# Two expert-choice stages of an eight-stage network: slot masks with the tile index innermost, probability parts moved to GpSimd, DRAM rows in partition-major order

## The chip, the cores and the metric

One Trainium2 chip, one of its cores. The metric is the device time of one execution of the whole program in microseconds (us). Five engines run their own queues beside each other: TensorE (PE; its weight loads are shown as PEld), VectorE (DVE), ScalarE (ACT), GpSimd (POOL) and SyncE (SP, here only for issuing DMAs). They meet through semaphores.

## The reference

Eight residual sublayers on `x` of 8 x 256 tokens with 128 features. Two of them (the second and the fourth) are the same expert-choice feed-forward layer, and the change is in that layer alone:

```python
xf = x.reshape(n_tok, h)                       # n_tok 2048, h 128
Sm = jax.nn.softmax(xf @ Wr + br, axis=-1)     # 8 experts
G_t, idx_t = jax.lax.top_k(Sm.T, n_tok // 8)   # each expert picks 256 tokens
tokens = xf[idx_t.T]
mid = jax.nn.silu(einsum('keh,ehf->kef', tokens, Wu) + bu)
out = einsum('kef,efh->keh', mid, W_down) + b_down
y = zeros_like(xf).at[idx].add(G[..., None] * out)
```

The layer's input is layer-normalised, and its output is added to `x`. The other six sublayers are four attentions and two token-choice expert layers; nothing in them changes.

## The kernel before, in words

`X`, the residual stream, lies in SBUF as [128 partitions, 16 tiles, 128 features]; token t is row t % 128 of tile t // 128. The function `expert_choice_ffn` runs twice, as stage f0 (about 243 to 383 us of the span) and stage f1 (about 680 to 821 us). Each run has two blocks, and an engine barrier ends each block.

The first block normalises, routes and chooses. `dve_layernorm_all` (L121) and `pool_rstd_all` (L147) work in four chunks of four tiles: DVE takes the statistics, GpSimd raises to the power -1/2 (L151, L153), DVE standardises each tile (L134). After chunk 3's power (the last), GpSimd has nothing more to do in this block. `pe_router` (L156) transposes a chunk (L173), ACT copies it to `zT` (L183), and PE multiplies it by the router weights (L164), in the order transposes of chunk c, routing of chunk c - 1. DVE makes the softmax `prob` (L2195 to L2201). PE transposes `prob` to `V`, which has one partition for each pair of tile and expert. Then 15 rounds of a search find each expert's threshold: DVE counts (L2213), PE sums the counts over an expert's partitions (L2178), DVE decides. The search takes from about 262 to 295 us in f0. After it DVE works out the slot number 1 to 256 of each chosen token (L2266), PE transposes the slots (L2185), and DVE makes `parts` (L2268 to L2272): for each token its tile number, its row number, and its probability as three bf16 numbers that add up to it. `slotT` (L2276), `second` (slot above 128), `place` (slot less 128 for the second half, L2278) and `rows` (L2280, L2281: `parts`, sorted into a first and a second half) follow.

SP meanwhile loads weights and writes two tables of 2048 rows of 512 bytes to DRAM: `x_d`, a copy of `X`, and `z_d`, the normalised rows. In both a token's row number is tile * 128 + partition.

The second block runs the experts. For expert e, `dve_hot` (L2290) compares a row of slot numbers 1 to 128 with the token's `place`, which gives 16 one-hot masks of 128 x 128 in one instruction; `pe_slots` (L2306) uses each mask as the stationary operand of a matmul that moves 10 columns of `rows`, and so picks token numbers and probabilities; `dve_tokens` (L2296 to L2300) copies the sums and makes `token` and `weight`. GpSimd gathers the rows of `z_d` with two indirect DMAs an expert (L2366), PE transposes them (L2314), multiplies up (L2321), ACT applies Silu (L2330), PE multiplies down (L2340), DVE weighs (L2347, L2355), and GpSimd adds the rows to `x_d` with two indirect DMAs an expert (L2377). GpSimd's queue is written by hand: the gathers of experts 0 to 3, then for each expert e its two scatters and the gathers of e + 4; a scatter waits until the scatters of the expert before it have landed. DVE's order: masks and tokens of experts 0 to 3, then for each e the mask of e + 4, the weighing of e, the tokens of e + 4. At the end SP reloads `X` from `x_d` (L2386). Stage a1 after f0 waits for the reload where it first reads `X`; after f1 a block with nothing but SP's wait for it stands (L2530).

Of the kernel before, what the change touches and what calls it, by code (L numbers as in the profile page):

```python
# [7 lines left out]
P = 128  # L8
BATCH, SEQ, DM = 8, 256, 128
TILES = BATCH * SEQ // P  # L10
# [4 lines left out]
ALU = mybir.AluOpType  # L15
# [3 lines left out]
BF16 = mybir.dt.bfloat16  # L19
# [87 lines left out]
CHUNK = 512  # L107
CHUNKS = BATCH * SEQ // CHUNK
CT = CHUNK // P
# [1931 lines left out]
def expert_choice_ffn(nc, stage, X, ident, reloaded, args):  # L2041
# [7 lines left out]
    E = EXPERTS0  # L2049
    with ExitStack() as ctx:  # L2050
        def sb(name, shape, dt=F32):
            return ctx.enter_context(nc.sbuf_tensor(f"{stage}_{name}", shape, dt))

        def ps(name, shape, dt=F32):
# [7 lines left out]
        earlier = sb("earlier", [P, P])  # L2062
        numbers = sb("numbers", [P, TILES, 2])
        iota = sb("iota", [P, P])
        iota_bf = sb("iota_bf", [P, P], BF16)
        wu = sb("wu", [P, E // 2, FF])
        bu = sb("bu", [P, E // 2, len(FT)])
        wd = sb("wd", [P, E, len(FT), DM])
# [3 lines left out]
        prob = sb("prob", [P, TILES, E])  # L2072
# [18 lines left out]
        slot = sb("slot", [P, P])  # L2091
        slotT = sb("slotT", [P, TILES, E])
        second = sb("second", [P, TILES, E])
        place = sb("place", [P, TILES, E], BF16)
        parts = sb("parts", [P, TILES, E, 5], BF16)
        rows = sb("rows", [P, TILES, E, HALVES, 5], BF16)
        rest = sb("rest", [P, TILES, E])
        hot = sb("hot", [P, 2, TILES, P], BF16)
        sums = sb("sums", [P, HALVES, 5])
        token = sb("token", [P, E, HALVES], I32)  # L2100
        weight = sb("weight", [P, E, HALVES])
# [13 lines left out]
        ps_lt = ps_l[:, 0:TILES * E].rearrange("p (n e) -> p n e", e=E)  # L2115
        ps_xa, ps_xb = (t[:].rearrange("p t c -> p (t c)") for t in ps_x)
        S = semaphores(nc, stage, ALL_LN_SEMS + """cleared loaded weights stored step exps shifted_logits probs V
            counted summed bits hot picked sums tokens xg_T xgT up mid down
            weighed y added """ + " ".join(f"gather{i}" for i in range(GATHERS)))


# [7 lines left out]
        SMALL = 7  # L2129

        with nc.Block() as block:
            @block.sync
            def _(sp):
                small = [(wr[:], args["Wr"]), (br[:], row_on_all(args["br"])), (same[:], args["same"]),
                         (earlier[:], args["earlier"]), (numbers[:], args["numbers"]), (iota[:], row_on_all(args["iota"])),
                         (steps_f[:], args["steps"].rearrange("(a r) n -> a r n", a=1).to_broadcast([P, ROUNDS, 3]))]
                for dst, src in small:
                    sp.dma_start(dst, src).then_inc(S["loaded"], 16)
                large = [(bd[:], args["b_down"].rearrange("(a e) n -> a e n", a=1).to_broadcast([P, E, DM]))]
                large += [(wu[:, g, :], args["W_up"][g]) for g in range(E // 2)]  # L2140
                for t, (f, m) in enumerate(FT):
                    large.append((wd[0:m, :, t, :], args["W_down"][:, f:f + m, :].rearrange("e f n -> f e n")))
                    large.append((bu[0:m, :, t:t + 1], args["b_up"][:, f:f + m, :].rearrange("g f a -> f g a")))
                large.append((x_d[:, :].rearrange("(n p) c -> p n c", p=P), X[:]))
                for dst, src in large:
                    with nc.allow_non_contiguous_dma(reason="biases, one value to a partition"):
                        sp.dma_start(dst, src).then_inc(S["weights"], 16)

                for c in range(CHUNKS):
                    sp.wait_ge(S["xn"], c + 1)  # L2150
                    dst = z_d[c * CHUNK:(c + 1) * CHUNK, :].rearrange("(n p) c -> p n c", p=P)
                    sp.dma_start(dst, B["xn"][:, c * CT:(c + 1) * CT, :]).then_inc(S["stored"], 16)
                sp.wait_ge(S["stored"], 16 * CHUNKS)
                sp.wait_ge(S["weights"], 16 * len(large))
                sp.wait_ge(S["loaded"], 16 * len(small))

            @block.gpsimd
            def _(pool):
                nc.gpsimd.memset(B["mhalf"][:], -0.5).then_inc(S["cleared"], 1)
                pool.wait_ge(S["cleared"], 1)  # L2160
                nc.gpsimd.memset(ones[:], 1.0).then_inc(S["cleared"], 1)
                pool_rstd_all(nc, pool, S, B)

            @block.scalar
            def _(act):
# [22 lines left out]
            def _(dve):  # L2188
# [10 lines left out]
                link(nc.vector.tensor_reduce(red[:], prob[:], AX.X, ALU.add))  # L2199
                link(nc.vector.reciprocal(red[:], red[:]))  # L2200
                nc.vector.tensor_tensor(prob[:], prob[:], wide(red), ALU.mult).then_inc(S["probs"], 1)  # L2201
                link(nc.vector.tensor_copy(iota_bf[:], iota[:]))
                dve.wait_ge(S["V"], 1)
                link(nc.vector.tensor_copy(V[:], ps_xa[:, 0:P]))

# [59 lines left out]

                nc.vector.scalar_tensor_tensor(slot[:], run[:], ps_l[:, 2:3], gt[:], ALU.add, ALU.mult).then_inc(S["counted"], 1)  # L2266

                nc.vector.tensor_copy(parts[:, :, :, 0:2], numbers[:, :, None, :].to_broadcast([P, TILES, E, 2]))  # L2268
                link(nc.vector.tensor_copy(parts[:, :, :, 2], prob[:]))
                link(nc.vector.tensor_tensor(rest[:], prob[:], parts[:, :, :, 2], ALU.subtract))  # L2270
                link(nc.vector.tensor_copy(parts[:, :, :, 3], rest[:]))
                link(nc.vector.tensor_tensor(parts[:, :, :, 4], rest[:], parts[:, :, :, 3], ALU.subtract))  # L2272


                dve.wait_ge(S["V"], 2)
                link(nc.vector.tensor_copy(flat(slotT), ps_xa[:, P:2 * P]))  # L2276
                link(nc.vector.tensor_scalar(second[:], slotT[:], float(P), None, ALU.is_gt))
                nc.vector.scalar_tensor_tensor(place[:], second[:], -float(P), slotT[:], ALU.mult, ALU.add)  # L2278
                five = second[:, :, :, None].to_broadcast([P, TILES, E, 5])
                link(nc.vector.tensor_tensor(rows[:, :, :, 1, :], parts[:], five, ALU.mult))  # L2280
                nc.vector.tensor_tensor(rows[:, :, :, 0, :], parts[:], rows[:, :, :, 1, :], ALU.subtract)  # L2281
# [5 lines left out]
        def dve_hot(dve, e):  # L2287

            wait_if(dve, S["picked"], e - 1)
            nc.vector.tensor_tensor(hot[:, e % 2], iota_bf[:, None, :].to_broadcast([P, TILES, P]),  # L2290
                                    place[:, :, e:e + 1].to_broadcast([P, TILES, P]), ALU.is_equal).then_inc(S["hot"], 1)

        def dve_tokens(dve, e):
            dve.wait_ge(S["picked"], e + 1)
            wait_if(dve, S["tokens"], 2 * e)
            nc.vector.tensor_copy(sums[:], ps_h[:]).then_inc(S["sums"], 1)  # L2296
            dve.wait_ge(S["sums"], e + 1)
            nc.vector.scalar_tensor_tensor(token[:, e, :], sums[:, :, 0], float(P), sums[:, :, 1], ALU.mult, ALU.add
                                           ).then_inc(S["tokens"], 1)
            nc.vector.tensor_reduce(weight[:, e, :], sums[:, :, 2:5], AX.X, ALU.add).then_inc(S["tokens"], 1)  # L2300

        def pe_slots(pe, e):
            wait_if(pe, S["sums"], e)
            pe.wait_ge(S["hot"], e + 1)
            for n in range(TILES):
                mm = nc.tensor.matmul(ps_h[:].rearrange("p h n -> p (h n)"), hot[:, e % 2, n, :],  # L2306
                                      rows[:, n, e, :, :].rearrange("p h n -> p (h n)"), start=n == 0, stop=n == TILES - 1)
            mm.then_inc(S["picked"], 1)

# [49 lines left out]
        with nc.Block() as block:  # L2359
# [23 lines left out]
            @block.sync  # L2383
            def _(sp):
                sp.wait_ge(S["added"], 16 * HALVES * E)
                sp.dma_start(X[:], x_d[:, :].rearrange("(n p) c -> p n c", p=P)).then_inc(reloaded, 16)  # L2386

            @block.tensor
            def _(pe):
# [210 lines left out]
```

## Time and profile before

| what | us |
|---|---|
| runs of the kernel: median (lowest to highest of 3) | 1631.19 (1627.57 to 1643.37) |
| the profiled execution's own time | 1623.01 |
| its span, first to last instruction | 1621.2 |
| PE, PEld, DVE, ACT, POOL busy | 1258.2, 811.7, 1004.7, 691.5, 504.7 |

The profiled execution is 8.2 us below the median of the runs, and 1.8 us lie around its span. The profile's page gives busy times and waits of each engine; a timeline gives instructions in order of time, merged where equal ones follow each other (x4 is four of them, and the duration is then that of the group). Shares of busy time say little here, since the two changed stages are chains in which one engine works while the others wait.

### The profile page before, as it was taken

What the parts mean: (1) busy time and instruction counts of PE and PEld (TensorE: products, weight loads), DVE (VectorE), ACT (ScalarE), POOL (GpSimd) and SP (SyncE); (2) the same over time, 40 slices, a digit from 0 to 9 for tenths busy, and PEclk for the clock granted to TensorE, in tenths of its full rate; (3) what the DMA queues carried; (4) which work ended last, traced back from release to release, by engine and by line L of the source; (5) the groups of instructions that cost most, each with busy time, mean ns of one, the idle gap of its engine ahead of it and who ended that gap; (6) DMA issues with size and microseconds to landing.
All of it is one profiled execution on the core that took longest, in us unless ns stands there. A gap on an engine that the chain in (4) does not pass through costs nothing. (4 is left out here: it accounts for less than half of the span.)

```text
span 1621.2 us, 28725 instructions
## 1 busy us (share of the span) xinstructions
PE 1258.2 (78%) x8808; PEld 811.7 (50%) x8808; DVE 1004.7 (62%) x3462; ACT 691.5 (43%) x1587; POOL 504.7 (31%) x730
## 2 busy tenths in 40 slices
PE   7899884362799999734429987899984788779998
PEld 5677663251355555433416653566652343356665
DVE  5877766633588887666217651676664776167676
ACT  6787870021677777301103554322221475522221
POOL 4544331272356655504624543000003330010000
PEclk9999995585699999856755997899995699889999
DMA  3000004022899999330254310000005431000001
GB/s 124 1 1 0 1 1 123 11 33 36 249 281 275 274 263 270 87 94 17 33 112 121 102 43 7 11 20 19 19 15 106 102 91 43 2 16 20 19 19 36
DMA packets 143339, 125.56 MB, mean 77 GB/s; under 512 B 12355, under 2 KB 137622, under 8 KB 143222
## 3 DMA queue, kind: packets, MB, share of 16 engines
q1 hardware_dynamic: 137590, 119.91, 27.6%
q0 software_dynamic: 5632, 4.20, 1.9%
q8 instruction: 61, 1.00, 0.3%
q14 instruction: 56, 0.46, 0.1%
HBM read 68.17 MB, written 54.00 MB: 75 GB/s over the span
## 5 line engine op out<-in xcount | busy, mean ns | idle before, releaser
L1590 DVE TENSOR_REDUCE a_nmax<-a_ps_n 128x2 f32<-128x512 f32 (+1 forms) x256 | 150.3, 619 | 75.1 <-PE a_ps_n L1396 42.3
L1904 ACT ACTIVATE f_act_h<-f_ps_a 128x512 f32<-128x512 f32 x136 | 81.2, 597 | 270.0 <-PE f_ps_a L1876 270.0
L1926 DVE SCALAR_TENSOR_TENSOR X<-f_ps_y,f_gate,X 128x128 f32<-128x128 f32 x544 | 153.1, 344 | 43.9 <-PE f_ps_y L1888 42.2
L1888 PEld LDWEIGHTS f_ps_y<-f_w,f_hT 128*128 128x128 f32 x1088 | 143.1, 193 | 74.3 <-issue 60.8
L1524 ACT ACTIVATE a_pT<-a_ps_w 128x512 f32<-128x512 f32 (+1 forms) x256 | 134.2, 545 | 99.0 <-PE a_ps_w L1381 97.6
L1170 POOL TENSOR_SCALAR a_sneg<-a_sneg,a_nmax 128x256 f32<-128x256 f32 x128 | 125.7, 984 | 99.1 <-DVE a_nmax L1080 99.0
L1888 PE MATMUL f_ps_y<-f_w,f_hT 128*128 128x128 f32 x1088 | 145.2, 277 | 9.9 <-DVE f_hT L1918 9.9
L1876 PE MATMUL f_ps_a<-f_zT,f_w 128*128 128x512 f32 x272 | 143.1, 609 | 0.0
L1877 PE MATMUL f_ps_b<-f_zT,f_w 128*128 128x512 f32 x272 | 141.4, 602 | 0.0
L1918 DVE TENSOR_TENSOR f_hT<-f_ps_b,f_act_h 128x512 f32<-128x512 f32 x136 | 94.1, 692 | 75.2 <-PE f_ps_b L1877 64.2
L1080 DVE CUSTOM_DVE_ANT_0 a_sneg<-a_ps_n,a_shifted 128x256 f32<-128x256 f32 x256 | 97.9, 420 | 44.9 <-PE a_ps_n L757 44.2
L354 POOL TENSOR_TENSOR a_qk<-a_by_cos,a_by_sin 128x512 f32<-128x512 f32 x64 | 81.9, 1280 | 125.1 <-DVE a_by_sin L347 109.3
L1391 PE MATMUL a_ps_n<-a_kT,a_qT 61*128 61x256 bf16 (+1 forms) x512 | 105.8, 301 | 18.5 <-DMA a_kT<-a_stacks 14.7
L929 ACT ACTIVATE a_pT<-a_ps_t 128x512 f32<-128x512 f32 x128 | 77.6, 608 | 57.5 <-PE a_ps_t L767 55.9
L1381 PE MATMUL a_ps_w<-a_qT,a_kT 64*128 64x256 bf16 (+1 forms) x512 | 89.5, 277 | 9.1 <-ACT a_pT L1524 7.0
L767 PE MATMUL a_ps_t<-ident,a_sneg 128*128 128x128 f32 x512 | 84.2, 289 | 3.8 <-ACT a_qT L907 2.4
L1877 PEld LDWEIGHTS f_ps_b<-f_zT,f_w 128*128 128x128 f32 x272 | 52.8, 194 | 67.1 <-issue 67.1
L920 ACT COPY a_psb<-a_ps_w 128x512 f32<-128x512 f32 x128 | 76.4, 598 | 15.0 <-PE a_ps_w L745 11.2
L2366 POOL DMA_INDIRECT f_xg<-f_z,f_token x32 | 43.2, 1351 | 124.0 <-DVE f_weight L2300 115.1
L2409 ACT COPY f_xgT<-f_ps_x 128x256 f32<-128x256 f32 x16 | 5.9, 372 | 175.9 <-PE f_ps_x L2314 175.9
L343 DVE TENSOR_TENSOR a_by_cos<-a_ps_qk,wide_rot 128x512 f32<-128x512 f32 x64 | 43.7, 683 | 54.6 <-ACT a_swapped L332 54.4
L424 PE MATMUL a_ps_o<-a_v,a_pT 128*128 128x128 f32 x384 | 58.6, 289 | 22.2 <-ACT a_pT L415 22.2
(326 smaller groups left out, 2780.2 us busy)
## 6 DMA issues: line engine op xcount, KB each, us to landing
a_scr<-a_psb SPq DMA_DIRECT2D x64, 514.0 KB, 6.1
a_shifted<-a_scr SPq DMA_DIRECT2D x64, 512.0 KB, 7.1
f_w<-in_experts SPq DMA_DIRECT2D x34, 192.0 KB, 2.4
a_stacks<-a_hi SPq DMA_DIRECT2D x32, 192.0 KB, 2.3
a_qT<-a_stacks SPq DMA_DIRECT2D x32, 192.0 KB, 3.3
a_kT<-a_stacks SPq DMA_DIRECT2D x32, 192.0 KB, 4.1
a_stacks<-a_mid SPq DMA_DIRECT2D x32, 128.0 KB, 1.9
f_wd<-in_W_down SPq DMA_DIRECT2D x4, 512.0 KB
```

The source lines that it names most:

```text
L767: mm = nc.tensor.transpose(ps_t[m % 2][:, (2 * r + jt) * P:(2 * r + jt + 1) * P], sneg[:, m % RING_S, r, jt * P:(jt + 1) * P], ident[:])
L1080: taken = nc.vector.tensor_tensor_reduce(sneg[:, m % RING_S, r, :], ps_n[s][:, r, :], shifted[:, it, h, :], -exp_scale, BIG, ALU.add, ALU. ...
L1170: nc.gpsimd.tensor_scalar(of, of, nmax[:, it, hs[0]:hs[0] + 1], None, ALU.subtract).then_inc(S["less_a"], 1)
L1381: mm = nc.tensor.matmul(bank(ps_w[s])[:, r, q0:SEQ], kT[rows(s, WROWS), b % RING, h // 2, jt * P:(jt + 1) * P], qT[rows(s, WROWS), b % RIN ...
L1391: mm = nc.tensor.matmul(out, qT[rows(s, NROWS), b % RING, h // 2, it * P:(it + 1) * P], kT[rows(s, NROWS), b % RING, h // 2, 0:keys], star ...
L1524: nc.scalar.activation(pair_of(pT[:, jt, :, q0:SEQ], quad, s), bank(ps_w[s])[:, :, q0:SEQ], ACT.Exp, scale=exp_scale).then_inc(S["expd"], 1)
L1590: nc.vector.tensor_reduce(pair_columns(nmax[:, b % 2, it, :], quad, s), scores_bank(b, n)[:, :, 0:keys_of(it)], AX.X, ALU.max, negate=True ...
L1876: nc.tensor.matmul(ps_a[c % 2][:], w[:, k, 0, :], zT[:, tok], start=True, stop=True).then_inc(S["up"], 1)
L1877: nc.tensor.matmul(ps_b[c % 2][:], w[:, k, 1, :], zT[:, tok], start=True, stop=True).then_inc(S["up"], 1)
L1888: mm = nc.tensor.matmul(ps_y[c % 2][:, t, :], hT[:, c % 2, t * P:(t + 1) * P], w[:, k, 2, :], start=True, stop=True)
L1918: nc.vector.tensor_tensor(hT[:, c % 2, :], ps_b[c % 2][:], act_h[:, c % 2, :], ALU.mult).then_inc(S["gated"], 1)
L1926: added = nc.vector.scalar_tensor_tensor(x, ps_y[c % 2][:, t, :], gate[:, c * CT + t, bass.ds(e + k, 1)], x, ALU.mult, ALU.add)
```

## The change

The mask's two inner dimensions are swapped: `hot` is [slot, tile], `place` is [expert, tile], and the slot numbers are laid out once a stage as a full table `slots_bf` of [128, 16] bf16 numbers (each slot number repeated for 16 tiles). The table is filled by GpSimd with one instruction of 2048 elements a partition, right after the last power of the layer normalisation. The mask of a tile that PE loads now has a step of 16 elements between its columns. The five instructions that make `parts` move from DVE's path after the search to GpSimd, which does them when `prob` is there. Rows of the DRAM tables are now partition * 16 + tile, so that each partition's 16 rows lie together.

```diff
-        iota_bf = sb("iota_bf", [P, P], BF16)
+        slots_bf = sb("slots_bf", [P, P, TILES], BF16)
-        place = sb("place", [P, TILES, E], BF16)
+        place = sb("place", [P, E, TILES], BF16)
-        hot = sb("hot", [P, 2, TILES, P], BF16)
+        hot = sb("hot", [P, 2, P, TILES], BF16)
...
-                large.append((x_d[:, :].rearrange("(n p) c -> p n c", p=P), X[:]))
+                large.append((x_d[:, :].rearrange("(p n) c -> p n c", p=P), X[:]))
...
-                    dst = z_d[c * CHUNK:(c + 1) * CHUNK, :].rearrange("(n p) c -> p n c", p=P)
+                    dst = z_d[:, :].rearrange("(p n) c -> p n c", p=P)[:, c * CT:(c + 1) * CT, :]
...
                 pool_rstd_all(nc, pool, S, B)
+                pool.wait_ge(S["loaded"], 16 * SMALL)
+                nc.gpsimd.tensor_scalar(slots_bf[:], iota[:, :, None].to_broadcast([P, P, TILES]), 0.0, None, ALU.add
+                                        ).then_inc(S["slots_set"], 1)
+                nc.gpsimd.tensor_copy(parts[:, :, :, 0:2], numbers[:, :, None, :].to_broadcast([P, TILES, E, 2]))
+                pool.wait_ge(S["probs"], 1)
+                nc.gpsimd.tensor_copy(parts[:, :, :, 2], prob[:]).then_inc(S["parts"], 1)
+                pool.wait_ge(S["parts"], 1)
+                nc.gpsimd.tensor_tensor(rest[:], prob[:], parts[:, :, :, 2], ALU.subtract).then_inc(S["parts"], 1)
+                pool.wait_ge(S["parts"], 2)
+                nc.gpsimd.tensor_copy(parts[:, :, :, 3], rest[:]).then_inc(S["parts"], 1)
+                pool.wait_ge(S["parts"], 3)
+                nc.gpsimd.tensor_tensor(parts[:, :, :, 4], rest[:], parts[:, :, :, 3], ALU.subtract).then_inc(S["parts"], 1)
...
-                link(nc.vector.tensor_copy(iota_bf[:], iota[:]))
...
-                nc.vector.tensor_copy(parts[:, :, :, 0:2], numbers[:, :, None, :].to_broadcast([P, TILES, E, 2]))
-                link(nc.vector.tensor_copy(parts[:, :, :, 2], prob[:]))
-                link(nc.vector.tensor_tensor(rest[:], prob[:], parts[:, :, :, 2], ALU.subtract))
-                link(nc.vector.tensor_copy(parts[:, :, :, 3], rest[:]))
-                link(nc.vector.tensor_tensor(parts[:, :, :, 4], rest[:], parts[:, :, :, 3], ALU.subtract))
+                dve.wait_ge(S["parts"], 4)
                 dve.wait_ge(S["V"], 2)
...
-                nc.vector.scalar_tensor_tensor(place[:], second[:], -float(P), slotT[:], ALU.mult, ALU.add)
+                nc.vector.scalar_tensor_tensor(place[:].rearrange("p e n -> p n e"), second[:], -float(P), slotT[:], ALU.mult,
+                                               ALU.add)
...
         def dve_hot(dve, e):
             wait_if(dve, S["picked"], e - 1)
-            nc.vector.tensor_tensor(hot[:, e % 2], iota_bf[:, None, :].to_broadcast([P, TILES, P]),
-                                    place[:, :, e:e + 1].to_broadcast([P, TILES, P]), ALU.is_equal).then_inc(S["hot"], 1)
+            if e == 0:
+                dve.wait_ge(S["slots_set"], 1)
+            nc.vector.tensor_tensor(hot[:, e % 2], slots_bf[:], place[:, e:e + 1, :].to_broadcast([P, P, TILES]), ALU.is_equal
+                                    ).then_inc(S["hot"], 1)
...
-            nc.vector.scalar_tensor_tensor(token[:, e, :], sums[:, :, 0], float(P), sums[:, :, 1], ALU.mult, ALU.add
+            nc.vector.scalar_tensor_tensor(token[:, e, :], sums[:, :, 1], float(TILES), sums[:, :, 0], ALU.mult, ALU.add
...
-                mm = nc.tensor.matmul(ps_h[:].rearrange("p h n -> p (h n)"), hot[:, e % 2, n, :],
+                mm = nc.tensor.matmul(ps_h[:].rearrange("p h n -> p (h n)"), hot[:, e % 2, :, n],
...
-                sp.dma_start(X[:], x_d[:, :].rearrange("(n p) c -> p n c", p=P)).then_inc(reloaded, 16)
+                sp.dma_start(X[:], x_d[:, :].rearrange("(p n) c -> p n c", p=P)).then_inc(reloaded, 16)
```

## Rows read from the trace of the kernel before

**Rows 1.** The page: its first line.

```profile
span 1621.2 us, 28725 instructions
```

**Rows 2.** Timeline of f0 after the search: start us, us, engine, line, operation, idle before.

```profile
300.23 0.35 DVE L2268 CAST f_parts<-f_numbers 128x256 bf16<-128x256 f32 x1
300.37 0.47 PE L2185 MATMUL f_ps_x<-ident,f_slot 128*128 128x128 f32 x1 [0.53 <-DVE f_slot L2266]
...
302.07 0.29 DVE L2276 COPY f_slotT<-f_ps_x 128x128 f32<-128x128 f32 x1
...
304.87 4.49 DVE L2290 TENSOR_TENSOR f_hot<-f_iota_bf,f_place 128x2048 bf16<-128x2048 bf16 x2 [0.31 <-PEq L2131]
```

**Rows 3.** Timeline of f0, the first gathers.

```profile
309.62 2.28 DVE L2290 TENSOR_TENSOR f_hot<-f_iota_bf,f_place 128x2048 bf16<-128x2048 bf16 x1
310.01 3.01 POOL L2366 DMA_INDIRECT f_xg<-f_z,f_token  x1 [57.46 <-DVE f_weight L2300]
...
313.32 1.97 POOL L2366 DMA_INDIRECT f_xg<-f_z,f_token  x1 [0.30 <-issue]
...
317.89 0.69 PE L2314 MATMUL f_ps_x<-ident,f_xg 128*128 128x128 f32 x2 [2.72 <-DMA f_xg<-f_z,f_token]
```

**Rows 4.** Timeline of f0, scatters and the masks beside them.

```profile
327.97 3.77 POOL L2377 DMA_INDIRECT f_x<-f_y,f_token  x1 [3.06 <-DVE f_y L2355]
...
331.52 2.28 DVE L2290 TENSOR_TENSOR f_hot<-f_iota_bf,f_place 128x2048 bf16<-128x2048 bf16 x1
332.05 3.19 POOL L2377 DMA_INDIRECT f_x<-f_y,f_token  x1 [0.30 <-issue]
...
344.57 2.88 POOL L2377 DMA_INDIRECT f_x<-f_y,f_token  x1 [0.30 <-issue]
```

**Rows 5.** Timeline of f1, the same phase.

```profile
763.54 1.63 POOL L2377 DMA_INDIRECT f_x<-f_y,f_token  x1 [2.54 <-DVE f_y L2355]
...
767.61 2.72 POOL L2366 DMA_INDIRECT f_xg<-f_z,f_token  x1 [0.30 <-DVE f_weight L2300]
...
778.34 2.83 POOL L2377 DMA_INDIRECT f_x<-f_y,f_token  x1 [0.30 <-issue]
```

**Rows 6.** Timeline of f0, a scatter of the tail.

```profile
370.51 1.56 POOL L2377 DMA_INDIRECT f_x<-f_y,f_token  x1 [2.48 <-DVE f_y L2355]
```

**Rows 7.** Groups by line and form, DVE: xcount | busy us, mean ns | idle before.

```profile
L2290 DVE TENSOR_TENSOR f_hot<-f_iota_bf,f_place 128x2048 bf16<-128x2048 bf16 x16 | 36.4, 2287 | 0.6 <-PEq L2131 0.6
...
L1069 DVE COPY a_kT<-a_ps_w 128x1024 bf16<-128x1024 bf16 x8 | 5.5, 692 | 4.4 <-PE a_ps_w L698 4.3
...
L2281 DVE TENSOR_TENSOR f_rows<-f_parts,f_rows 128x640 bf16<-128x640 bf16 x2 | 1.6, 799 | 0.1
```

**Rows 8.** Groups by line and form, POOL.

```profile
L1170 POOL TENSOR_SCALAR a_sneg<-a_sneg,a_nmax 128x256 f32<-128x256 f32 x128 | 125.7, 984 | 99.1 <-DVE a_nmax L1080 99.0
...
L1657 POOL CAST a_mid<-a_rest 128x512 bf16<-128x512 f32 x16 | 9.8, 611 | 66.3 <-DVE a_rest L1582 58.9 <-DMA a_stacks<-a_hi 7.4
```

**Rows 9.** Timeline of the first attention: a GpSimd and a DVE instruction that meet.

```profile
40.17 1.80 POOL L2498 MEMSET k<- 128x2048 bf16 x1
40.24 1.95 DVE L397 TENSOR_SCALAR a_probn<-a_prob,a_inv 128x128 f32<-128x128 f32 x2
```

**Rows 10.** Timeline of f0, the last chunk of the layer normalisation.

```profile
251.52 1.02 POOL L153 TENSOR_TENSOR f_rstd<-f_veps,f_mhalf 128x4 f32<-128x4 f32 x1
...
252.58 1.12 DVE L134 TENSOR_SCALAR f_xn<-X,f_mv,f_rstd 128x128 f32<-128x128 f32 x4 [0.46 <-POOL f_rstd L153]
...
254.88 0.90 PEld L173 LDWEIGHTS f_ps_x<-ident,f_xn 128*128 128x128 f32 x4
```

**Rows 11.** Timeline of f0, weight loads of two kinds.

```profile
250.91 1.78 PEld L164 LDWEIGHTS f_ps_l<-f_wr,f_zT 128*128 128x128 f32 x8
...
309.49 0.51 PEld L2306 LDWEIGHTS f_ps_h<-f_rows,f_hot 128*128 128x128 bf16 x16 [1.77 <-DVE f_sums L2296]
```

**Rows 12.** Line L2386, the reload of X: last line of the answer.

```profile
DMA to landing us min/median/max: 6.2/6.2/6.3
```

More of the change, by code:

```diff
@@ L2117, in expert_choice_ffn @@
         S = semaphores(nc, stage, ALL_LN_SEMS + """cleared loaded weights stored step exps shifted_logits probs V
-            counted summed bits hot picked sums tokens xg_T xgT up mid down
+            counted summed bits hot picked sums tokens slots_set parts xg_T xgT up mid down
             weighed y added """ + " ".join(f"gather{i}" for i in range(GATHERS)))
```

## The prediction

> **What bounds the kernel now.** I read the page's first line for the scale [rows 1], skipped its engine shares (no one engine bounds a span made of eight stages in a row), and went to the timeline of the stages that change, then to the groups by line and form for the price of each operation. The reader is to see three things. After the search f0 is a chain: DVE makes `parts` while PE has long transposed the slots [rows 2], then two masks run back to back before the first tokens are out [rows 2], and GpSimd idles until then (57.46 us before its first gather) [rows 3]. In the expert phase GpSimd's queue sets the pace: its indirect DMAs follow each other at the 0.30 us "issue" gap [rows 3, 4]. And those DMAs are longer wherever a mask runs: the gather at 310.01 takes 3.01 us against a mask from 309.62 to 311.90, and ends 1.1 us after it; the scatter at 332.05 takes 3.19 against a mask that ends at 333.80 [rows 3, 4], where an undisturbed scatter takes 1.56 [rows 6]. So a mask costs twice: on DVE and, through GpSimd's wait, on the queue that sets the pace.
>
> A page of the Trainium skill is at odds with that. "SBUF — State Buffer" (Who interferes with whom) says that a `tensor_tensor` does not hold up descriptor generation, which it marks as inferred. By it shorter masks would give GpSimd nothing back; the rows just named decide otherwise.
>
> **The change part by part.** All sums are against the profiled execution, 1623.0 us.
>
> *Parts off DVE's path.* The transposed slots are there at 300.37 + 0.47 = 300.84, but `slotT` starts at 302.07 [rows 2], behind five instructions. A hand-over takes some 0.05 to 0.1 us (0.04 at 252.54 to 252.58) [rows 10], so `slotT` starts at about 300.94: 1.1 us less a stage, **-2.2**. DVE's new wait for four parts ends long before: GpSimd has the whole search, some 33 us, for four instructions. Bounds: no gain is possible above 1.15, and the strided write of `place` may take 0.2 of it back.
>
> *Masks.* 2048 elements take 2.287 us and 640 take 0.799 [rows 7], so 1.06 ns an element and 0.12 us fixed. A bf16 copy of 1024 takes 0.692 [rows 7]: 0.56 ns an element. With the tile innermost all three operands of the compare have unit steps; if the compare then runs at the copy's rate it takes 0.12 + 2048 x 0.56 ns = 1.26, by exactly half the old slope 1.20. I take 1.22, 1.06 less a mask. The other bound is 2.29: the one bf16 `tensor_tensor` here whose operands already have unit steps, L2281, runs at the slow rate (0.799 for 640) [rows 7]. Its runs are only five elements long, the new ones 16 and a whole table, so I take the copy as the nearer row and keep the other end as a rival.
>
> The Trainium skill's "VectorE: DVE Perf Modes" (The perf-mode tier table) gives 1224 ns for a bf16 `tensor_tensor` of 2048. That page would have L2281 fast as well, and the row says no, so the doubt stays.
>
> Where it counts: (a) two masks stand before the first tokens, 2 x 1.06 = 2.1 a stage, **-4.2**. (b) First gathers, counted from the third mask's start H: today gather 0's second half ends at 313.32 + 1.97 = 315.29, H + 5.67 [rows 3]. With masks of 1.22 the first half is free at H + 1.22 and ends 1.12 later at 2.34; the second starts at 2.64, meets the fourth mask's end at 2.78 and ends 0.85 later at 3.63. That is 2.0 less up to the first transpose at 317.89 [rows 3], on which up, Silu, down and the first scatter hang: two stages **-4.0**. (c) Scatters in f0: the first half (3.77) ends with its mask 1.06 earlier; the second half then starts at about 3.0 after the first's start, before mask 6 (331.52, 3.55 after it [rows 4]), and takes 1.6 in place of 3.19. GpSimd reaches the next gather 2.7 earlier, and the scatter at 344.57 (2.88) gets 1.06 back: -3.8. In f1 the first scatter is not held up (1.63), so only the gather at 767.61 (2.72) and the scatter at 778.34 (2.83) gain, 1.0 each [rows 5]: -2.0. Together **-5.8**. The other four masks' weight and y steps have slack: GpSimd's queue stays what ends last. Nothing in the tail changes (each scatter waits 2.5 us for the landing of the one before, 1.56 + 0.30 + 1.56 of its own) [rows 6].
>
> *DRAM rows.* Stores are hidden under the search. The reload lands 6.2 after its issue [rows 12]; in f0 that lies beside a1's preparation, in f1 all engines wait. Bounds 0 and 2 (1 MB in longer runs); I take **-0.5**. Gathers and scatters move the same 512-byte rows.
>
> *The slot table on GpSimd.* This speaks against the change. GpSimd's last power ends at 251.52 + 1.02 = 252.54, and DVE's last four standardisations start at 252.58 [rows 10]. The fill needs only loads that are in by then, so it starts at that same moment. What happens when two such instructions meet is seen in an attention stage [rows 9]: a memset of 2048 elements starts at 40.17, a pair of DVE `tensor_scalar` 0.07 later, and the pair takes 1.95 and ends 0.22 after the memset, where four standardisations of 128 columns take 1.12 undisturbed [rows 10]. The first to start keeps DVE out nearly to its end. L134 is the same operation from SBUF to SBUF, so chunk 3 waits for the fill, and the copy of `numbers`, which stands right behind it in GpSimd's queue. Its price: nearest by operation is a GpSimd `tensor_scalar`, 984 ns for 256 elements [rows 8]; less some 0.22 fixed that is 3.0 ns an element, so 6.2 us for 2048. By the GpSimd cast (611 ns for 512 [rows 8], 0.8 ns an element) it would be 1.85. I take the same operation, 6.2. `numbers` adds 0.4 (256 at the cast's rate). The four standardisations end at 252.52 + 6.2 + 0.4 - 0.3 + 1.12 = 259.9. PE wants them at 254.88 [rows 10]; behind PE's transposes the routing of chunks 2 and 3, the softmax and the search all wait. Cost 5.0 a stage, **+10.0**; 0.7 a stage at the cast's price, 0 if DVE starts first.
>
> *Small things.* GpSimd's four parts run in the first 2 us of the search, beside DVE; a cast or a scalar-tensor step may meet one: 0 to 0.4 a stage; with `place` I put **+0.6**. Dropping the `iota` cast is worth nothing, since DVE waits for PE there.
>
> *Mask loads on PE.* Sixteen loads take 0.51, 32 ns each; f32 loads take 1.78 / 8 = 222 ns [rows 11]. Loads at a step of 32 bytes are nowhere in the trace. Up to about 65 ns they hide under the next mask; I put nothing, and keep 222 as a bound.
>
> Sum: -2.2 - 4.2 - 4.0 - 5.8 - 0.5 + 10.0 + 0.6 = -6.1, so 1616.9 for an execution like the profiled one. That one lies 8.2 below the median of the runs; against the median, 1631.2 - 6.1 = **1625.1**.
>
> **Rivals.**
> (A) *The fill is cheap.* GpSimd's cast price, or DVE getting in first. For it: memsets and casts on GpSimd run under 0.9 ns an element; against: the only `tensor_scalar` of size here is 3 to 4 times as slow [rows 8]. The lock then costs 1.4 in place of 10.0: -14.7, 1616.5.
> (B) *The masks stay at 2.29.* For it: L2281 [rows 7]. All of (a) to (c) goes, 14.0, while the fill still blocks: -2.2 - 0.5 + 10.0 + 0.6 = +7.9, 1639.1, slower. It decides from the point where a mask saves less than 6.1 / 14.0 of 1.06, that is at 1.8 us or more.
> (C) *Strided mask loads become the bound.* At 222 ns sixteen take 3.55. The first tokens then come 1.22 + 3.55 + 0.2 after the first mask's start, 0.4 later than today's 4.5, so (a) is lost and 0.4 added, 5.0 in two stages: -1.1, 1630.1. For it: nothing like it has been measured here; against: PE has idle time before each of these loads (1.77) [rows 11].
>
> By the Trainium skill's "SBUF — State Buffer" (Door 1: The DMA port swizzle, its note on cachelines) each access to a new 16-byte line pays a penalty, and a bf16 step of 16 elements is such a case; "TensorE: Matmul & The Clock Gate" (Weight-path perf modes) in turn lists strided weights as allowed for the fast load. The first would bring (C), the second not; no row here tells them apart.
>
> **How the numbers follow.** Forecast 0.43, (A) 0.27, (B) 0.15, (C) 0.15. The forecast's own range is 1621 to 1630 (the fill's price by 1 us either way, small terms, the runs' scatter); with (A) and most of (B) in it, 1613 to 1638. About 1% (16 us) is what a measurement of this kernel can tell from no change. Faster by more needs (A) and every other term at its better end, 0.18; slower by more needs (B) with a dearer fill or slower DMAs, 0.05; the rest, 0.77, is within 1%.
>
> **What would show it.** Right: the fill on GpSimd at about 6 us with the last L134 group drawn out to 7; L2290 at about 1.2; the first gather some 2 us after the third mask's start; `slotT` 0.1 after PE's transpose; router end some 5 us later relative to the stage's start, and last landing 8 to 9 us earlier relative to the router's end. Wrong: a fill below 3 us or a group L134 of 1.1 (then A); masks above 1.8 (B); L2306 loads above 65 ns with DVE waiting for PE at L2296 (C).

## The result, and the profile after

The kernel with the change took 1612.34 us (median of 4 runs, 1604.16 to 1626.32) against 1629.38 before (4 runs), ratio 0.9897 [0.985, 0.9945]. That lies 0.7 us below the low end of the forecast range. Repeated unaltered it took 1620.49 (8 runs) against 1629.56 (17 runs), ratio 0.9940 [0.9906, 0.9975], inside the range. The two differences, 17.0 and 9.1 us, say how coarse medians of a few runs are here; the four runs of the first comparison went from 1604.16 at a granted TensorE clock of 0.864 to 1626.32 at 0.841 (means over the span between its levels of 2.4 and 1.2 GHz, as a share of the higher).

So the steps are judged inside the two changed stages. A stage is measured from DVE's first statistics (`bn_stats`) to the first instruction of the next stage: for f0 the memset of GpSimd at the head of a1, for f1 the first DVE instruction behind the wait for the reload. What lies outside the two stages is the same code in every kernel here, and its sum goes from 1337.5 to 1348.5 us between profiles for no reason of the change.

The times below are in us after the stage's first statistics, read from the timelines of the two profiled executions.

| event | f0 before | f0 after | f1 before | f1 after |
|---|---|---|---|---|
| DVE starts `prob` (router done) | 15.26 | 18.93 | 15.21 | 18.96 |
| slot numbers (search done) | 55.70 | 59.35 | 55.61 | 59.37 |
| `slotT` | 57.81 | 60.34 | 57.72 | 60.36 |
| first mask | 60.61 | 63.46 | 60.53 | 63.49 |
| tokens of expert 0 | 65.29 | 66.23 | 65.21 | 66.25 |
| first transpose of gathered rows | 73.63 | 72.51 | 72.63 | 71.46 |
| first scatter | 83.71 | 82.30 | 83.10 | 81.55 |
| last scatter | 134.00 | 128.55 | 131.58 | 127.27 |
| next stage | 139.55 | 134.10 | 141.55 | 135.88 |

The stages lose 5.45 and 5.67 us, 11.1 together. The profiled execution took 1615.37 (before 1623.01). The page's first line after it, as [rows 1]:

```profile
span 1613.3 us, 28721 instructions
```

The timeline of f0 after the change, where GpSimd fills the slot table, as [rows 10]:

```profile
251.89 1.02 POOL L153 TENSOR_TENSOR f_rstd<-f_veps,f_mhalf 128x4 f32<-128x4 f32 x1
252.90 5.39 POOL L2164 TENSOR_SCALAR f_slots_bf<-f_iota 128x2048 bf16<-128x2048 f32 x1
252.95 6.11 DVE L134 TENSOR_SCALAR f_xn<-X,f_mv,f_rstd 128x128 f32<-128x128 f32 x4 [0.46 <-POOL f_rstd L153]
...
258.25 0.58 POOL L2166 CAST f_parts<-f_numbers 128x256 bf16<-128x256 f32 x1
...
259.12 0.71 PEld L173 LDWEIGHTS f_ps_x<-ident,f_xn 128*128 128x128 f32 x4 [3.40 <-DVE f_xn L134]
```

The fill starts 0.05 before DVE's last standardisations and keeps DVE out: L134 takes 6.11 and ends 0.77 after the fill. The copy of `numbers` behind the fill does not push DVE back a second time. PE waits 3.40 for the last chunk, and `prob` starts 3.7 later in each stage.

The same timeline after the search, as [rows 2, 3]:

```profile
304.39 0.47 PE L2197 MATMUL f_ps_x<-ident,f_slot 128*128 128x128 f32 x1 [0.53 <-DVE f_slot L2277]
304.97 0.29 DVE L2281 COPY f_slotT<-f_ps_x 128x128 f32<-128x128 f32 x1 [0.64 <-PE f_ps_x L2197]
...
305.55 0.69 DVE L2283 SCALAR_TENSOR_TENSOR f_place<-f_second,f_slotT 128x128 bf16<-128x128 f32 x1
...
308.09 2.36 DVE L2298 TENSOR_TENSOR f_hot<-f_slots_bf,f_place 128x2048 bf16<-128x2048 bf16 x2 [0.31 <-PEq L2131]
...
309.37 1.08 PEld L2314 LDWEIGHTS f_ps_h<-f_rows,f_hot 128*128 128x128 bf16 x16 [4.81 <-DVE f_hot L2298]
...
310.93 1.22 DVE L2298 TENSOR_TENSOR f_hot<-f_slots_bf,f_place 128x2048 bf16<-128x2048 bf16 x1
311.32 1.94 POOL L2374 DMA_INDIRECT f_xg<-f_z,f_token  x1 [43.15 <-DVE f_weight L2308]
...
313.55 0.97 POOL L2374 DMA_INDIRECT f_xg<-f_z,f_token  x1 [0.30 <-issue]
...
317.14 0.69 PE L2322 MATMUL f_ps_x<-ident,f_xg 128*128 128x128 f32 x2 [2.24 <-DMA f_xg<-f_z,f_token]
```

`slotT` starts 0.11 after PE's transpose ends, where it was 1.23 behind it. Two masks take 2.36 instead of 4.49. The gather at 311.32 ends 1.11 after the mask of 310.93 to 312.15, just as the one before ended 1.1 after its mask; with a shorter mask the wait is shorter.

The timeline of f0's scatters, as [rows 4]:

```profile
326.90 0.17 DVE L2304 COPY f_sums<-f_ps_h 128x10 f32<-128x10 f32 x1 [0.25 <-PE f_ps_h L2314]
326.93 1.64 POOL L2385 DMA_INDIRECT f_x<-f_y,f_token  x1 [4.61 <-DVE f_y L2363]
...
327.25 1.21 DVE L2298 TENSOR_TENSOR f_hot<-f_slots_bf,f_place 128x2048 bf16<-128x2048 bf16 x1
...
328.88 1.56 POOL L2385 DMA_INDIRECT f_x<-f_y,f_token  x1 [0.30 <-issue]
...
339.95 2.20 POOL L2385 DMA_INDIRECT f_x<-f_y,f_token  x1 [0.30 <-issue]
```

The first two take 1.64 and 1.56, as undisturbed ones do [rows 6], where they took 3.77 and 3.19. The first is not held because it starts 0.32 ahead of its mask; in the kernel before, the scatter at 327.97 started 0.03 behind its mask:

```profile
327.94 2.28 DVE L2290 TENSOR_TENSOR f_hot<-f_iota_bf,f_place 128x2048 bf16<-128x2048 bf16 x1
```

The mask starts later now, since DVE first waits 0.25 for PE's sums, and PE's sixteen mask loads before them take 1.08 instead of 0.51 (309.37 above, [rows 11]). No run has the short masks without the slow loads, so that link is read from the trace and not tested. One scatter in f0 still meets a mask, and pays 0.6 instead of 1.3.

Groups by line and form after the change (xcount | busy us, mean ns of one | idle before), as [rows 7]; the gathers and scatters were L2366 and L2377 before, 43.2 us at a mean of 1351 ns and 57.2 at 1789:

```profile
L2385 POOL DMA_INDIRECT f_x<-f_y,f_token x32 | 51.3, 1604 | 30.6 <-DVE f_y L2363 13.4 <-DMA f_x<-f_y,f_token 9.9 <-issue 7.3
...
L2374 POOL DMA_INDIRECT f_xg<-f_z,f_token x32 | 34.4, 1076 | 95.4 <-DVE f_weight L2308 86.3 <-issue 9.1
...
L2298 DVE TENSOR_TENSOR f_hot<-f_slots_bf,f_place 128x2048 bf16<-128x2048 bf16 x16 | 19.3, 1217 | 0.6 <-PEq L2131 0.6
```

A mask takes 1217 ns, 1.07 less. GpSimd spends 8.8 us less in gathers and 5.9 less in scatters.

And the reload of X, the last line of its answer, as [rows 12]:

```profile
DMA to landing us min/median/max: 4.7/4.9/5.0
```

It lands 1.3 us sooner after its issue.

### The profile page after: what moved, and what is told of

Its sections match the earlier page's. It is cut to its first block and busy times, and to the rows that moved or that the text cites. A ratio compares the mean times of both kernels' runs of the same rounds, so it can differ in the third digit from the quotient of the medians.

```text
span 1613.3 us, 28721 instructions
## 1 busy us (share of the span) xinstructions
PE 1268.8 (79%) x8808; PEld 821.7 (51%) x8808; DVE 997.5 (62%) x3450; ACT 692.3 (43%) x1587; POOL 506.2 (31%) x742
## 5 line engine op out<-in xcount | busy, mean ns | idle before, releaser
L1888 PEld LDWEIGHTS f_ps_y<-f_w,f_hT 128*128 128x128 f32 x1088 | 142.2, 192 | 73.8 <-issue 60.8
L920 ACT COPY a_psb<-a_ps_w 128x512 f32<-128x512 f32 x128 | 76.3, 597 | 15.2 <-PE a_ps_w L745 11.1
L1428 PE MATMUL a_ps_o<-a_pT,a_v 128*32 128x256 f32 (+1 forms) x1024 | 71.4, 403 | 1.6 <-POOL a_pT L1676 0.9
```

Source lines behind the costliest of these rows:

```text
L1888: mm = nc.tensor.matmul(ps_y[c % 2][:, t, :], hT[:, c % 2, t * P:(t + 1) * P], w[:, k, 2, :], start=True, stop=True)
```

## The experiments

The theory after this reading: three things move the time. The fill locks DVE out of the standardisations (a loss of 3.7 a stage); the faster masks shorten DVE's path to the first tokens; and, larger, they stop keeping GpSimd's indirect DMAs waiting. The rivals: the masks are worth what DVE itself saves and no more; the DRAM rows make the indirect DMAs faster; GpSimd's parts cost in the search what they save behind it.

Stage differences below are against the profile of before, f0 and f1. Which DMAs a mask holds depends on who starts first. In the ten traces whose masks read both operands from SBUF, 55 indirect DMAs start ahead of a mask that begins beside them, and all take the undisturbed time (0.94 to 1.02 us for a gather, 1.63 or 1.64 for a scatter); 108 start while a mask runs, and 107 of them end 0.8 to 1.5 us after its end. The one exception is f1's first scatter in the profile of before, at 763.54 and 1.63 long [rows 5]. Its mask starts 0.03 ahead of it, as in f0, and here takes 2.34; in e5, with the same masks, the scatter is held. The two lines of e5 follow that of before:

```profile
763.51 2.34 DVE L2290 TENSOR_TENSOR f_hot<-f_iota_bf,f_place 128x2048 bf16<-128x2048 bf16 x1
```

```profile
765.96 2.28 DVE L2290 TENSOR_TENSOR f_hot<-f_iota_bf,f_place 128x2048 bf16<-128x2048 bf16 x1
765.99 3.77 POOL L2377 DMA_INDIRECT f_x<-f_y,f_token  x1 [2.62 <-DVE f_y L2355]
```

From the first scatter to the last, f1 took 48.48 us before. In f0 before and in both stages of e5, e6 and e9, all with slow masks in SBUF, it took 50.2 to 50.5. So f1 of before is some 2 us short by chance, and a difference of that size in f1 alone says nothing.

**The change again, unaltered (e1).**

> The changed kernel once more, unaltered. Theory: the two stages are 11.1 us shorter by the traces (134.1 and 135.9 us from their first statistics to the next stage's start, 139.6 and 141.6 before), the rest is scatter of the other stages' granted clock, so the ratio lies near 0.993. Rival: something outside the two stages has gained too, and the ratio stays at 0.990 or below with the two stages unchanged.

1620.49 as told above, 9.1 us less than before. Its stages come out 6.02 and 5.29 shorter, as in the first profile (5.45, 5.67), though its span is 1618.3 where that one's is 1613.3. The stages repeat within 0.6 us; what differs between the runs lies outside them.

**The fill on DVE (e2).** DVE makes the table while it waits for the router; all else is the change.

```diff
-                nc.gpsimd.tensor_scalar(slots_bf[:], iota[:, :, None].to_broadcast([P, P, TILES]), 0.0, None, ALU.add
-                                        ).then_inc(S["slots_set"], 1)
...
+                nc.vector.tensor_copy(slots_bf[:], iota[:, :, None].to_broadcast([P, P, TILES])).then_inc(S["slots_set"], 1)
                 dve.wait_ge(S["router"], CHUNKS)
```

> The slot table is filled by DVE while it waits for the router logits; GpSimd keeps the parts. Theory (GpSimd's fill keeps DVE's last standardisations out, and costs 3.7 us a stage): the last group of L134 goes back to under 2 us, the first softmax step comes 15.3 us after the stage's first statistics as before the change (19.0 in the changed kernel), and the time is 7.4 us below the changed kernel's. Rival (the 3.7 us come from elsewhere, the loads or PE's order): the softmax start stays at 19.

1612.18 (6 runs), ratio to before 0.9876 [0.9845, 0.9907], 8.3 us below e1 on the same chip. The timeline at the same place:

```profile
252.91 0.55 POOL L2164 CAST f_parts<-f_numbers 128x256 bf16<-128x256 f32 x1
252.99 1.21 DVE L134 TENSOR_SCALAR f_xn<-X,f_mv,f_rstd 128x128 f32<-128x128 f32 x4 [0.46 <-POOL f_rstd L153]
...
254.33 1.23 DVE L2204 CAST f_slots_bf<-f_iota 128x2048 bf16<-128x2048 f32 x1
...
259.81 0.29 DVE L2206 TENSOR_TENSOR f_prob<-f_ps_l,f_br 128x128 f32<-128x128 f32 x1 [4.25 <-PE f_ps_l L164]
```

DVE needs 1.23 us for what took GpSimd 5.39, and then still waits 4.25 for PE. `prob` is back at 15.15 and 15.14, the stages are 9.28 and 8.62 shorter than before. So the fill's place cost 3.8 and 3.0 us a stage (against the first profile of the change).

**The same fill as a copy on GpSimd (e3).**

```diff
-                nc.gpsimd.tensor_scalar(slots_bf[:], iota[:, :, None].to_broadcast([P, P, TILES]), 0.0, None, ALU.add
-                                        ).then_inc(S["slots_set"], 1)
+                nc.gpsimd.tensor_copy(slots_bf[:], iota[:, :, None].to_broadcast([P, P, TILES])).then_inc(S["slots_set"], 1)
```

> The same fill on GpSimd at the same place, as a copy with conversion instead of an add of zero. Theory (the length of the fill alone sets the cost): a cast at 0.8 ns an element takes 1.85 us in place of 5.39, L134's last group about 2.6 us, the softmax start 15.7 to 16 us after the stage's first statistics, 6 us below the changed kernel. Rival (any GpSimd instruction of 2048 elements with this broadcast input takes over 5 us): no change against it.

1611.01 (8 runs), ratio 0.9905 [0.9874, 0.9936]; stages 9.37 and 8.67 shorter. The timeline:

```profile
252.61 1.89 POOL L2164 CAST f_slots_bf<-f_iota 128x2048 bf16<-128x2048 f32 x1
252.69 2.79 DVE L134 TENSOR_SCALAR f_xn<-X,f_mv,f_rstd 128x128 f32<-128x128 f32 x4 [0.46 <-POOL f_rstd L153]
```

Same engine, place and bytes, another instruction: 1.89 instead of 5.39. DVE is still locked out, but L134 takes 2.79 where it took 6.11, and `prob` starts only 0.4 later than before. With e2 this shows that the loss is the fill's duration, not that GpSimd works there at all.

**The slow fill inside the search (e4).** The add of zero moves behind GpSimd's last part.

```diff
                 nc.gpsimd.tensor_tensor(parts[:, :, :, 4], rest[:], parts[:, :, :, 3], ALU.subtract).then_inc(S["parts"], 1)
+                nc.gpsimd.tensor_scalar(slots_bf[:], iota[:, :, None].to_broadcast([P, P, TILES]), 0.0, None, ALU.add
+                                        ).then_inc(S["slots_set"], 1)
```

> GpSimd's add of zero moved behind the parts, into the search. Theory (GpSimd keeps DVE's operations out only where they read two operands from SBUF or copy from SBUF to SBUF, and the search has such steps in each round): the softmax start is back at 15.3 us, but one round of the search is drawn out by some 4 to 5 us, so the time is that of the changed kernel within 2 us. Rival (the small operands of three columns don't meet GpSimd): the search is as long as before, and the time 7.4 us below the changed kernel's.

1613.93 (4 runs), ratio 0.9890 [0.9860, 0.9921]. `prob` starts at 15.20, but `slot` comes 43.02 after it instead of 40.42: the search is 2.6 longer in each stage. The timeline shows where:

```profile
264.93 5.39 POOL L2173 TENSOR_SCALAR f_slots_bf<-f_iota 128x2048 bf16<-128x2048 f32 x1
...
265.76 2.83 DVE L2243 SCALAR_TENSOR_TENSOR f_trial<-f_reached,f_steps_f,f_base 128x3 int32<-128x3 f32 x1 [0.16 <-DVE f_passed L2229]
268.52 0.20 DVE L2245 SCALAR_TENSOR_TENSOR f_found_f<-f_reached,f_steps_f,f_found_f 128x1 f32<-128x1 f32 x1
...
269.45 0.90 DVE L2239 TENSOR_SCALAR f_base<-f_steps_f,f_found_f 128x3 f32 x1
...
270.41 0.22 DVE L2243 SCALAR_TENSOR_TENSOR f_trial<-f_reached,f_steps_f,f_base 128x3 int32<-128x3 f32 x1
```

A step on three elements with two tensors in SBUF takes 2.83 instead of 0.22. It comes through at 268.59, 1.7 before the fill ends, and the next step of that kind takes 0.20 beside the running fill; the `tensor_scalar` behind them ends at 270.35, when the fill has ended (270.32). The counts between them (L2224) run undisturbed. The fill costs wherever it meets DVE's path, and less here than in the layer normalisation: a round grew by 2.6 and not by the 4 to 5 expected, and the stages are 1.2 and 0.8 shorter than in the first profile of the change.

**The DRAM rows alone (e5).** The kernel before, with the tables' rows at partition * 16 + tile.

```diff
-                large.append((x_d[:, :].rearrange("(n p) c -> p n c", p=P), X[:]))
+                large.append((x_d[:, :].rearrange("(p n) c -> p n c", p=P), X[:]))
...
-            nc.vector.scalar_tensor_tensor(token[:, e, :], sums[:, :, 0], float(P), sums[:, :, 1], ALU.mult, ALU.add
+            nc.vector.scalar_tensor_tensor(token[:, e, :], sums[:, :, 1], float(TILES), sums[:, :, 0], ALU.mult, ALU.add
...
-                sp.dma_start(X[:], x_d[:, :].rearrange("(n p) c -> p n c", p=P)).then_inc(reloaded, 16)
+                sp.dma_start(X[:], x_d[:, :].rearrange("(p n) c -> p n c", p=P)).then_inc(reloaded, 16)
```

> The kernel before with the DRAM rows partition-major and nothing else. Theory: the reload lands 1.2 to 1.5 us earlier, which counts in f1 alone: f1 140.3 us from its first statistics to the next stage's start in place of 141.6, f0 unchanged at 139.6, ratio 0.999. Rival (tokens that a gather or scatter touches in a row now lie 8 KB apart, and land later): the waits of 2.5 us before the last scatters grow, and the last scatter starts later than 134.0 us in f0.

In f1 the next stage starts 5.16 after the reload's issue, before 6.62: 1.46 gained where all engines wait for it, nothing in f0. The indirect DMAs are no faster: gathers 41.5 us and scatters 60.8, together 102.3 (before 100.4), so the rival that the rows shorten them falls. The timed result, 1625.88 against 1632.32 (0.9960 [0.9931, 0.9989]), is 6.4 us better than the kernel before, which the stages don't show (-0.46 and +0.87). The kernel before took 1629.56 and 1626.29 beside the other experiments, so part of it may be that kernel's own level here; that stays open, for e6 too.

**The parts alone (e6).** The kernel before, with the five instructions for `parts` in GpSimd's queue as in the change.

```diff
-                nc.vector.tensor_copy(parts[:, :, :, 0:2], numbers[:, :, None, :].to_broadcast([P, TILES, E, 2]))
-                link(nc.vector.tensor_copy(parts[:, :, :, 2], prob[:]))
...
+                dve.wait_ge(S["parts"], 4)
                 dve.wait_ge(S["V"], 2)
```

> The kernel before with the probability parts on GpSimd and nothing else. Theory: slotT starts 1.0 us after the slots' instruction starts in place of 2.1, the search is as long as before (37.5 us from V to the slots), each stage 1.1 us shorter, 2.2 in all, ratio 0.9987. Rival (GpSimd's four instructions hold up the first rounds of the search): the search grows by up to 1 us and the gain is gone.

`slotT` follows `slot` after 1.00 and 0.99 instead of 2.11; the search takes 40.43 in both stages, as before. The 1.1 a stage is there and costs nothing in the search. Of it f0 keeps 0.65, as its router result came 0.3 later in this execution. In f1 it is lost again further down: the stage ends 1.6 later than before, with the first scatter held (3.76) as in e5, so this lies within f1's scatter. Timed 1624.24 against 1632.32, 0.9949 [0.9921, 0.9977].

**The masks alone (e7).** The kernel before with the new layout of `slots_bf`, `place` and `hot`, the table filled by DVE; `place` and the mask's operands are changed as in the change.

```diff
-        hot = sb("hot", [P, 2, TILES, P], BF16)
+        hot = sb("hot", [P, 2, P, TILES], BF16)
...
+                link(nc.vector.tensor_copy(slots_bf[:], iota[:, :, None].to_broadcast([P, P, TILES])))
                 dve.wait_ge(S["router"], CHUNKS)
```

> The kernel before with the masks' new layout and nothing else; the table is filled by DVE while it waits for the router. Theory: masks of 1.22 us; the first tokens come 1.9 us earlier, the first transposed gather another 2.1, the last scatter 7 to 8 us earlier than before in f0 and 6 to 7 in f1, about 14 us in all, ratio 0.991. Rival (most of the gain is the parts and the fill's cover): under 8 us.

1612.76 (4 runs) against 1632.32, ratio 0.9870 [0.9839, 0.9901]; stages 7.74 and 7.32 shorter. The masks alone give more than the whole change, which gives part of it back to the fill. Of the 7.7 in f0, 1.5 are there by expert 0's tokens; 6.2 come after them, where GpSimd's queue sets the pace.

**Slow masks that read only one operand from SBUF (e8).** The kernel before, with `place` in PSUM (as f32). `ps_d` and `ps_h` share a PSUM bank to make room, which adds two waits on PE.

```diff
-        place = sb("place", [P, TILES, E], BF16)
...
+        ps_place = ps("ps_place", [P, 512])
+        place = ps_place[:, 0:TILES * E].rearrange("p (n e) -> p n e", e=E)
...
+            wait_if(pe, S["y"], e - AHEAD + 1)
             pe.wait_ge(S["hot"], e + 1)
...
+            pe.wait_ge(S["sums"], min(e + AHEAD, E))
```

> The kernel before with place kept in PSUM, so that the slow mask reads one operand from SBUF instead of two (the sums share a PSUM bank with the experts' output, which adds two waits on PE). Theory (a mask with two SBUF operands keeps GpSimd from reading the token numbers for its indirect DMA): masks stay at 2.2 to 2.4 us, but the first gathers take 0.94 to 1.0 us each in place of 3.01 and 1.97, the first transposed gather comes 2 us earlier and the last scatter 4 us or more in f0; 6 to 10 us in all. Rival (descriptors wait for any mask, or for DVE's time as such): gathers of 2 to 3 us beside masks as before, and a time within 1 us of before or above it through the added waits.

1615.02 (4 runs) against 1632.32, ratio 0.9894 [0.9853, 0.9935]; stages 6.52 and 5.51 shorter with masks as slow as ever, more than the 6 to 10 in all that was expected. In f0 this holds although the router's result came 1.1 later in this execution. The groups, and the first gathers of f0:

```profile
L2381 POOL DMA_INDIRECT f_x<-f_y,f_token x32 | 50.8, 1586 | 32.5 <-DVE f_y L2359 15.3 <-DMA f_x<-f_y,f_token 9.9 <-issue 7.3
L2292 DVE TENSOR_TENSOR f_hot<-f_iota_bf,f_ps_place 128x2048 bf16<-128x2048 bf16 x16 | 36.3, 2279 | 0.6 <-PEq L2133 0.6
L2370 POOL DMA_INDIRECT f_xg<-f_z,f_token x32 | 31.6, 988 | 125.0 <-DVE f_weight L2302 115.9 <-issue 9.1
```

```profile
311.04 2.28 DVE L2292 TENSOR_TENSOR f_hot<-f_iota_bf,f_ps_place 128x2048 bf16<-128x2048 bf16 x1
311.43 1.24 POOL L2370 DMA_INDIRECT f_xg<-f_z,f_token  x1 [58.57 <-DVE f_weight L2302]
...
312.97 0.97 POOL L2370 DMA_INDIRECT f_xg<-f_z,f_token  x1 [0.30 <-issue]
```

The gather at 311.43 runs through beside the mask and takes 1.24, a little over the 0.94 to 1.0 expected, where the one of [rows 3] took 3.01. From expert 0's tokens to the next stage f0 takes 66.63 and f1 70.84 (before 74.26 and 76.34; masks alone 68.05 and 70.65). So what the fast masks give behind the first tokens is had without any faster mask, when the mask leaves GpSimd alone.

**Place as f32 in SBUF (e9).** The run before had changed memory and type at once.

```diff
-        place = sb("place", [P, TILES, E], BF16)
+        place = sb("place", [P, TILES, E])
```

> The kernel before with place as f32 in SBUF instead of bf16 in SBUF; layout, fill and rows stay. The run with place in PSUM had changed two things for the mask, the memory and the type. If the memory counts (two operands in SBUF keep GpSimd's indirect DMAs waiting), nothing changes here: masks 2.28 to 2.29, gathers 1351 and scatters 1789 ns on the mean (within 60), both stages within 1 us of before. The rival, that the f32 type moved the mask out of GpSimd's way, expects gathers of about 990 and scatters of about 1590 ns, and some 6 us a stage less.

1625.36 (8 runs) against 1626.29 (9 runs), ratio 1.0008 [0.9973, 1.0043]. The timeline of f0:

```profile
310.70 2.28 DVE L2290 TENSOR_TENSOR f_hot<-f_iota_bf,f_place 128x2048 bf16<-128x2048 bf16 x1
311.09 3.01 POOL L2366 DMA_INDIRECT f_xg<-f_z,f_token  x1 [57.47 <-DVE f_weight L2300]
```

The gather takes 3.01 again; gathers and scatters sum to 102.5 us (before 100.4, e8 82.4). It was the memory: the indirect DMAs wait for a mask that reads both operands from SBUF, and not for one that reads `place` from PSUM. The mean of the scatters missed the expectation (1906 ns, not within 60 of 1789), and f1 is 1.9 longer. Both come mainly from f1's first two scatters, which are held here as in e5 (mean 1901 ns) and were not in the profile of before.

## Why the prediction was right or wrong

Most of the mechanisms held; the sum was too small, -6.1 against -11.1 in the stages (the timed differences, -17.0 and -9.1, lie around that). Of the 10.9 us between -6.1 and -17.0, 5.0 are in the stages; the other 5.9 are not, and the repeated run does not show them. That the first median fell below the range is in that part scatter. From the table of events, both stages together:

| term | forecast | shown | from |
|---|---|---|---|
| fill on GpSimd | +10.0 | +7.4 | start of `prob`, 3.67 + 3.75 |
| parts off DVE's path | -2.2 | -2.2 | `slot` to `slotT` |
| small things | +0.6 | +0.6 | `slotT` to first mask |
| two masks before the tokens | -4.2 | -3.8 | first mask to tokens |
| first gathers | -4.0 | -4.3 | tokens to first transpose |
| up, Silu, down | 0 | -0.7 | first transpose to first scatter |
| scatters | -5.8 | -6.8 | first to last scatter, 4.04 + 2.76 |
| reload | -0.5 | -1.4 | last scatter to next stage |

**The step that failed** is the fill's price: "I take the same operation, 6.2", and 5.0 a stage with the copy of `numbers` and a hand-over. The instruction took 5.39. `numbers` cost nothing: DVE was through at 259.06, 0.77 after the fill's end and beside that copy (258.25 to 258.83), where the forecast had it wait for both. So PE lost 3.7 a stage, 2.6 us less in two stages. The nearest row, 984 ns for 256 elements [rows 8], was the right kind of row; 5.39 for 2048 is 2.6 ns an element, not 3.0. What I had as the cheap rival's price is real for the other instruction: e3's copy took 1.89 against the 1.85 worked out from [rows 8], and cost 0.4 a stage where 0.7 stood.

The second is the gains behind the tokens. Scatters and reload came 1.9 larger than the forecast. In the scatters f0's number was met (4.0 for 3.8), but not by its steps, so the fit is partly luck. The forecast had the first scatter still held by a shorter mask, 2.7 us long; it took 1.64, because it started first. The first pair so gave 3.8 instead of 2.7, and the scatter that still met a mask gave 0.7 instead of 1.06. In f1 the forecast's 2.0 was read from the one execution whose first scatter got through (1.63, against 3.76 or 3.77 in e5, e6 and e9). The change gave 2.8 against that profile; against the 50.4 us from first to last scatter in f1 of those three runs it gives 4.7, and the two stages then some 13 (an estimate from these profiles). The reload gave its gain in f1 alone, where everything waits for it; the rows by themselves are worth 1.46 there (e5), where I took 0.5 of a bound of 2. The last 0.7 sits between the first transpose and the first scatter. In f0 that stretch took 9.8 to 10.1 with every kernel; in f1 it took 10.1 where masks are fast or `place` is in PSUM, and 10.5 to 11.3 with slow masks in SBUF. No run tells which step brought it.

**Rival A** did not come about: the fill ran at `tensor_scalar`'s rate, with DVE behind it. **Rival B** fell: 1217 ns, on the value taken (1.22). The compare runs at the fast rate with runs of 16, while the `tensor_tensor` with runs of five stayed at 798 ns for 640. **Rival C** fell as priced: sixteen loads took 1.08 instead of 0.51 [rows 11], 67 ns each and not 222. That is just above the 65 that I gave as hidden, and its sign was met by that little: the masks-to-tokens term lost 0.2 a stage against the forecast, and DVE waits some 0.1 for PE's sums. The nothing that I put on these loads was nearly right there. In the expert phase it was not: DVE waits 0.25 for the sums, and the mask then starts behind the first scatter instead of ahead of it.

The reading that a mask costs twice was the argument that carried most, and e8 with e9 shows it. The Trainium skill's "SBUF — State Buffer" (Who interferes with whom) says that a DVE instruction with two SBUF inputs contends with a GpSimd instruction that reads SBUF; e4 and the pair of e8 and e9 agree, except that e4's second such step ran undisturbed. Its inference on the same place, that a `tensor_tensor` does not hold up descriptor generation, does not carry over to these indirect DMAs, 3.01 against 1.24 us. Whether the reading of the token numbers waits or the making of the descriptors, no run tells.

Of the three cases, "within 1%" was the likeliest case. The repeated run lies there (0.6%), the first one just outside it (1.03%).

## What to carry to other kernels

Before moving work to an engine with idle time, look at what its neighbour does in that moment: this table cost 3 to 4 us a stage as an add in GpSimd's queue, 0.4 as a copy there (e3), and nothing in DVE's wait for the router (e2). By the medians e2 and e3 are 17.4 and 18.5 us below the kernel before; their ratios, 0.9876 and 0.9905, do not tell the two apart. When GpSimd's indirect DMAs set the pace, look for DVE instructions with two operands in SBUF beside them, and at which of the two starts first. Here, shortening such masks or moving one of their operands to PSUM was worth more than the time that DVE saved. A term read from a single pair of instructions that start 0.03 us apart can be chance: look at more than one execution. When a gain is a few microseconds in two stages of 140, measure the stages, since medians of a few runs differed by 8 us for the same kernel.

## What was not expected of the hardware

- GpSimd's rate depends on the instruction: 2048 elements, f32 to bf16, took 5.39 us as an add of zero and 1.89 as a copy. The Trainium skill's "GPSIMD Engine Reference" (Engine selection) calls operations with one input roughly line-rate there; the add of zero took 4.4 times DVE's 1.23 for the same table.
- A DVE instruction with two SBUF operands came through 1.7 us before the end of the GpSimd instruction that held it up, and the next of its kind was not held at all; one `tensor_scalar` came through only at the end (e4).
- Writing `place` at a step of 16 elements took 0.69 instead of 0.29 us for 128 elements, and the first `rows` instruction behind it 1.07 instead of 0.86; e7, with the parts still on DVE, shows the same two numbers.
- The reload from partition-major rows landed 4.9 us after its issue instead of 6.2.
